# Token rows flipped two groups ahead, a reordered opening, and the last two scatters of a routed expert kernel without a wait between them

**Trace summary.** How to read it: one execution, slowest core, us unless ns; L and a number is a source line. 1 busy time by engine, 2 the same in 40 slices (tenths; PEclk the granted TensorE clock), 3 DMA queues, 4 the chain that set the end, 5 groups by cost and what they waited for, 6 DMA issues and landing times.

```text
span 460.0 us, 15024 instructions
## 1 busy us (share of the span) xinstructions
PE 408.2 (89%) x5132; PEld 376.2 (82%) x5132; DVE 276.4 (60%) x588; ACT 215.6 (47%) x375; POOL 249.6 (54%) x281
## 2 busy tenths in 40 slices
PE   0689699898868998999999999999999999999960
PEld 0457488677658998999999999999999999999950
DVE  2787787787847878655665566564665556433320
ACT  5714465656483532454454544545445455332320
POOL 4777687788675417767776776433323233242221
PEclk9999799999897999899999999999999999999995
DMA  8997161111123345547666566554544411111121
GB/s 275 328 383 264 61 239 48 46 46 58 57 68 93 97 117 165 148 124 180 152 170 153 148 152 160 131 128 117 97 115 111 91 13 20 18 11 23 11 23 12
DMA packets 24476, 53.50 MB, mean 116 GB/s; under 512 B 3622, under 2 KB 12198, under 8 KB 24140
## 3 DMA queue, kind: packets, MB, share of 16 engines
q1 hardware_dynamic: 15580, 36.92, 26.6%
q0 software_dynamic: 8432, 14.56, 15.8%
q10 hardware_dynamic: 432, 1.57, 0.9%
HBM read 46.35 MB, written 8.91 MB: 120 GB/s over the span
## 4 chain that ended last, share of the span: by engine, by line
PE 64%; DVE 12%; issue 8%; POOL 4%; ACT 4%; DMA 3%; SPq 1%; ACTq 0%; DVEq 0%; POOLq 0%
PE bank L1606 40%; PE bank L1622 19%; POOL rstd L441 2%; DMA w_lo<-in_gains 2%; PE bank L1532 2%; DVE area_n L1008 1%; ACT area_n L672 1%; DVE w_hi L1038 1%; DVE stats L1018 1%; PE bank L1662 1%; DVE w_lo L950 1%; DVE area_n L1012 1%; DMA out<-area_n,idx_end 1%; DVE w_lo L1077 1%; ACT w_hi L749 1%
## 5 line engine op out<-in xcount | busy, mean ns | idle before, releaser
L1606 PE MATMUL bank<-area_h,w_hi 128*128 128x128 f16 x2240 | 194.1, 220 | 1.7 <-DVE area_h L1162 1.3
L1606 PEld LDWEIGHTS bank<-area_h,w_hi 128*128 128x128 f16 x2240 | 153.4, 99 | 3.7 <-DVE area_h L1162 1.4
L1606 PE MATMUL bank<-area_h,w_lo 128*128 128x128 f16 x1120 | 155.1, 220 | 0.0
L828 ACT ACTIVATE area_h<-area_h 128x512 f16<-128x512 f32 x70 | 44.1, 630 | 131.4 <-DVE area_h L1205 117.4
L1622 PE MATMUL bank<-w_hi,area_h 128*128 128x256 f16 x560 | 103.0, 273 | 0.6 <-DVE area_h L1210 0.6
L1606 PEld LDWEIGHTS bank<-area_h,w_lo 128*128 128x128 f16 x1120 | 87.0, 99 | 0.0
L1077 DVE SCALAR_TENSOR_TENSOR w_lo<-staged,w_hi (+1 forms) x64 | 62.0, 1008 | 40.7 <-ACT w_hi L730 40.6
L1622 PE MATMUL bank<-w_lo,area_h 128*128 128x256 f16 x280 | 76.3, 273 | 0.0
L635 POOL DMA_INDIRECT out<-area_n,idx_now x33 | 58.7, 1778 | 28.9 <-POOL area_n L629 28.9
L1210 DVE TENSOR_TENSOR area_h<-area_h 128x512 f16<-128x512 f32 x70 | 49.1, 702 | 26.4 <-ACT area_h L828 26.4
L526 POOL DMA_INDIRECT area_x<-c_rows,gather_i x44 | 48.7, 1107 | 24.9 <-issue 23.8
(11 more groups left out here) (223 smaller groups left out, 530.6 us busy)
## 6 DMA issues: line engine op xcount, KB each, us to landing
staged<-in_moe_w SPq DMA_DIRECT2D x56, 384.0 KB
staged<-in_moe_w SPq DMA_DIRECT2D x2, 1536.0 KB, 15.2
c_rows<-w_lo SPq DMA_DIRECT2D x8, 256.0 KB, 2.2
area_h<-in_x SPq DMA_DIRECT2D x1, 1536.0 KB, 19.1
area_x<-in_x_cols SPq DMA_DIRECT2D x5, 256.0 KB, 2.8
w_lo<-in_int_w ACTq DMA_DIRECT2D x1, 768.0 KB, 6.8
w_hi<-in_mlp_w SPq DMA_DIRECT2D x1, 768.0 KB
area_x<-in_x_cols SPq DMA_DIRECT2D x1, 768.0 KB, 21.3
```

The source lines that it names most:

```text
L828: act.activation(h_hi[:, h * HF:(h + 1) * HF, :], hidden[:, h, :].rearrange("p (c n) -> p c n", c=HF), ACT.Copy).then_inc(h_hi_done, 1)
L1606: last = mm(ps[:, f * P:(f + 1) * P], part[:, col:col + P], rows[:, xp * KC + k, :], start=(i == 0), stop=(i == 3 * KC - 1))
```

**Timings so far.**

- time, median of 3 runs: 461.71 us (459.17 to 463.47)
- the profiled execution: time, span: 462.41 us, 460.0 us
- TensorE matmuls busy: 408.2 us, 89% of the span
- VectorE, ScalarE, GpSimd busy: 276.4, 215.6 and 249.6 us
- TensorE's mean granted clock: 0.968 of full speed
- first expert matmul: 142.92 us
- rows of the last slot ready, its scatter's issue: 446.02 us, 448.70 us
- slots computed: 35

**Computes.**

```python
h = _ln(x, pw_g[pathway_ids], pw_b[pathway_ids])
h = _ln(h, cp_g[compartment_ids], cp_b[compartment_ids])
t = _ln(x, tm_g[time_steps], tm_b[time_steps])
m = x + _mlp_ln(memory_state, mem_W1, mem_b1, mem_W2, mem_b2, mem_g, mem_be)[:, None, :]
n = x + _mlp_ln(noise_state, ...)
r = x + _mlp_ln(resource_state, ...)
s = _ln(x, ms_g[scale_type], ms_b[scale_type])
cat = jnp.concatenate([w[0] * h, w[1] * t, w[2] * m, w[3] * n, w[4] * r, w[5] * s], axis=-1)
c = _mlp_ln(cat, int_W1, int_b1, int_W2, int_b2, int_g, int_be)
# experts: E=8, TOP_K=2, H=256, F=1024
topv, topi = jax.lax.top_k(jnp.einsum('bth,eh->bte', c, router_w) + router_b, TOP_K)
gates = jax.nn.softmax(topv, axis=-1)
for e in range(8):
    w = jnp.sum(gates * (topi == e), axis=-1)
    h = silu(c @ gate_w[e].T) * (c @ up_w[e].T)
    acc = acc + (h @ down_w[e].T) * w[..., None]
return x + acc
```

**Modification.**

1. In the groups, TensorE flips the token rows of group g + 2 after the second layer of group g, where it flipped those of group g + 1 at the head of group g; ScalarE evacuates them there. 2. The opening has a new order on all engines: three runs of warming matmuls (20, 16 and 5, where there was one of 2), the side networks and weight remainders ahead of the gains, parts of the table product at another place, the statistics and one-hot columns for later tokens inside group 0, and other places for the row gathers of the pathway table. 3. In the last group the gather of slot 0 is issued ahead of the power step, and pieces of the first experts' weights are split at other places. 4. In the expert slots VectorE makes the low part of the first half before it copies out the next slot's rows. 5. The last expert has at least two slots (one more slot in the bounds of the tables), so that the last two scatters go to different rows of the same expert; the second doesn't wait for the first, and rows past the last token are dropped by a bounds check.

```diff
@@ -35,7 +35,7 @@
 ES, NE = 4, 8
-NSLOT = TOPK * T // P + ES + E - 1
+NSLOT = TOPK * T // P + ES + E
 NS = NSLOT + 1
@@ -200,6 +200,7 @@
         slots_e = sb("slots_e", [P, 4, E], F32)
+        fewest = sb("fewest", [P, E], F32)
         slot_f = sb("slot_f", [P, 8, NS], F32)
@@ -364,7 +365,7 @@
             sp.dma_start(x_sb[:, GT:2 * GT], x_tiles[:, GT:2 * GT]).then_inc(x1_in, 16)
-            for dst, src in ((side_w2, mlp_w2), (side_rows, mlp_rows)):
+            for dst, src in ((side_rows, mlp_rows), (side_w2, mlp_w2)):
                 sp.dma_start(dst[:], src).then_inc(side2_in, 16)
@@ -483,6 +484,8 @@
             const(pool.memset(ones_e[:], 1.0))
+            const(pool.memset(fewest[:, 0:E - 1], float(P)))
+            const(pool.memset(fewest[:, E - 1:], float(2 * P)))
             const(pool.memset(bias_sb[:, 3:6, :, :], 0.0))
@@ -498,7 +501,7 @@
             pool.tensor_copy(ident16[:], ident[:]).then_inc(consts_ready, 1)
-            gather_pw(range(2, 5))
+            gather_pw(range(2, 7))
@@ -530,18 +533,14 @@
                 opening = isinstance(g, int) and g == 0
-                if not opening:
-                    rstd_c_and_x(g - 1, g + 2, g * 2 + 5 if not isinstance(g, int) or g < NG - 1 else g * 2 + 4)
-                if opening:
-                    gather_pw([12])
-                if isinstance(g, int) and g == 1:
-                    gather_pw([14, 15])
-                if has(g - 2):
-                    back_low(g - 2)
                 if not has(g + 1):
...
                     gather_slot(0)
+                if not opening:
+                    rstd_c_and_x(g - 1, g + 2, g * 2 + 5 if not isinstance(g, int) or g < NG - 1 else g * 2 + 4)
+                if has(g - 2):
+                    back_low(g - 2)
                 if has(g - 1):
@@ -555,31 +554,30 @@
                     rstd_h(2)
-                    gather_pw([13])
-            rstd_h(0)
+                    gather_pw([12, 13])
+                if isinstance(g, int) and g == 1:
+                    gather_pw([14, 15])
...
             pool.tensor_tensor(w1x, w1[:, 2], w1[:, 3], ALU.add).then_inc(w1_summed, 1)
+            pool.wait_ge(side_var, 1)
+            pool.tensor_tensor(side_rs[:], side_ve[:], neg_half[0:SB, 0:1], ALU.pow).then_inc(side_rstd, 1)
             pool.wait_ge(w1_summed, 1)
             pool.tensor_tensor(w1x, w1x, w1[:, 4], ALU.add).then_inc(w1_ready, 1)
-            gather_pw([5])
             input_low(0, 0)
             input_low(0, 1)
-            pool.wait_ge(side_var, 1)
-            pool.tensor_tensor(side_rs[:], side_ve[:], neg_half[0:SB, 0:1], ALU.pow).then_inc(side_rstd, 1)
+            rstd_h(0)
+            gather_pw([7])
             rstd_c_and_x(-1, 1, 3)
-            input_low(0, 2)
             pool.wait_ge(w2_in, 32)
...
                 .then_inc(router_ready, 1)
-            gather_pw([6, 7])
+            gather_pw([8])
+            input_low(0, 2)
+            gather_pw([9, 10])
             rstd_h(1)
-            gather_pw([8])
+            gather_pw([11])
             rstd_c_and_x(-1, 2, 5)
-            gather_pw([9, 10, 11])
             groups(pool, group)
@@ -648,10 +646,11 @@
                 pool.wait_ge(end_copied, 1)
-                pool.wait_ge(scattered, (ahead + i) * 16)
+                if i == 0:
+                    pool.wait_ge(scattered, ahead * 16)
                 pool.sem_inc(pool_held, 1)
                 pool.indirect_dma_start(out, bass.IndirectOffsetOnAxis(ap=idx_end[:, i:i + 1], axis=0), y_end[i], None,
-                                        compute_op=ALU.add).then_inc(scattered, 16)
+                                        bounds_check=T - 1, oob_is_err=False, compute_op=ALU.add).then_inc(scattered, 16)
             pool.wait_ge(scattered, (ahead + 2) * 16)
@@ -708,13 +707,6 @@
             act.activation(gains3, gain_f, ACT.Copy).then_inc(gain_part, 1)
-            act.wait_ge(w1_late_in, 16)
-            for i in (2, 3, 4):
-                scale_w1(i)
-            act.wait_ge(gain_rest, 1)
-            for q in (2, 1):
-                act.activation(gains3[32 * q:32 * q + 32], gain_f[32 * q:32 * q + 32], ACT.Copy).then_inc(gain_part, 1)
             act.wait_ge(side_in, 16 * 3)
@@ -722,8 +714,14 @@
                                    bias=cols[:, 2 + 2 * m + k:3 + 2 * m + k]).then_inc(side_silu, 1)
+            act.wait_ge(gain_rest, 1)
+            for q in (2, 1):
+                act.activation(gains3[32 * q:32 * q + 32], gain_f[32 * q:32 * q + 32], ACT.Copy).then_inc(gain_part, 1)
+            act.wait_ge(w1_late_in, 16)
+            for i in (2, 3, 4):
+                scale_w1(i)
             turned_x(0)
-            norm_h(0)
@@ -779,14 +777,14 @@
                 else:
-                    if has(g + 1):
-                        turned_x(g + 1)
+                    if not has(g + 1):
+                        split_high(g - 1)
                     norm_c(g - 1)
...
                     input_high(g + 1, 0, 2)
-                    if has(g + 2):
+                    if has(g + 2) and not opening:
                         norm_x(g + 2)
@@ -795,23 +793,27 @@
                     input_high(g + 1, 2, 3)
+                if not has(g + 1):
+                    split_high(g)
                 if not opening:
...
                     act.wait_ge(hot_ready, 2)
-                if not opening:
+                if not opening and has(g + 1):
                     split_high(g - 1)
                 if has(g + 2):
+                    turned_x(g + 2)
                     norm_h(g + 2)
...
                 else:
-                    for q in (g, NPC, NPC + 1):
+                    for q in (NPC, NPC + 1):
                         split_high(q)
             input_high(0, 0, 2)
+            norm_h(0)
             turned_h(0)
@@ -995,9 +997,8 @@
-            def pathway(g, ranked=-1):
-                rank = has(ranked)
+            def pathway_rows(g, rank=-1):
                 dve.wait_ge(xn_ready, g * GT + GT)
@@ -1006,18 +1007,21 @@
                 v.tensor_tensor(h1, xn, pw[:, ds(g * GT, GT), 0:D], ALU.mult).then_inc(h_step, 1)
-                if rank:
-                    rank_values(ranked)
+                if has(rank):
+                    rank_values(rank)
                 dve.wait_ge(h_step, g * 6 + 1)
                 v.tensor_tensor(h1, h1, pw[:, ds(g * GT, GT), D:2 * D], ALU.add).then_inc(h_step, 1)
-                if rank:
-                    rank_places(ranked)
+            def pathway_variance(g, rank=-1):
+                if has(rank):
+                    rank_places(rank)
                 dve.wait_ge(h_step, g * 6 + 2)
...
                     v.bn_stats(stats[:, 2, j], h1[:, j]).then_inc(h_step, 1)
-                if rank:
-                    rank_top(ranked)
+                if has(rank):
+                    rank_top(rank)
                 dve.wait_ge(h_step, g * 6 + 4)
@@ -1025,6 +1029,10 @@
                 v.tensor_scalar(neg_mean[:, 2], mean_var[:, 2, :, 0], -1.0, None, ALU.mult).then_inc(hvar_ready, 1)
+            def pathway(g, rank=-1):
+                pathway_rows(g, rank)
+                pathway_variance(g, rank)
@@ -1084,33 +1092,30 @@
             norm_x(0)
+            w1_low_parts()
             gain_parts()
-            pathway(0)
             dve.wait_ge(hot_in, 32)
             hot_columns(slice(0, 2 * GW))
+            pathway_rows(0)
             gain_low()
-            w1_low_parts()
+            side_norm()
             gained(0, 0)
             gained(0, 1)
+            pathway_variance(0)
+            side_columns()
             dve.wait_ge(x1_in, 16)
             variance_x_c(1, -1)
-            side_norm()
+            side_bias()
+            norm_x(1)
             gained(0, 2)
-            side_columns()
-            norm_x(1)
-            pathway(1)
-            side_bias()
-            dve.wait_ge(hot2_in, 16)
-            hot_columns(slice(2 * GW, T))
-            dve.wait_ge(x_in, 16)
-            variance_x_c(2, -1)
+            pathway_rows(1)
             dve.wait_ge(table_done, 1)
...
             v.tensor_tensor(table3[64:96], table_f[64:96], table3[64:96], ALU.subtract).then_inc(table_ready, 1)
+            pathway_variance(1)
             dve.sem_inc(topk_step, 6)
@@ -1177,6 +1182,12 @@
                     gained(g + 1, 1)
+                if opening:
+                    dve.wait_ge(x_in, 16)
+                    variance_x_c(2, -1)
+                    dve.wait_ge(hot2_in, 16)
+                    hot_columns(slice(2 * GW, T))
+                    norm_x(2)
                 if has(g + 1) and not has(g + 2):
@@ -1190,9 +1201,10 @@
                 if not has(g + 1):
-                    for q in (g - 1, g, NPC, NPC + 1):
+                    for q in (g - 1, g):
                         split_low(q)
                     rows_out(0, x_first)
+                    split_low(NPC)
@@ -1218,8 +1230,8 @@
                 product(s, 0)
+                low_part(s, 0)
                 rows_out(s + 1)
```

(45 more changed lines are left out.)

**Forecast.** The prediction took TensorE to bound the expert stage and gains to come elsewhere: 6, 3.5, 1.5 and 1.7 us, in sum 12.7, shaded to 12; 461.7 - 12 = 449.7 us, range 443 to 458 us.

**Effect.** The edit cost 1.5% of the run time.

The changed kernel takes 469.79 us (median of 4 runs, 465.45 to 470.17) where the kernel before takes 462.07: a ratio of 1.0151, with a 95% interval of 1.011 to 1.0192. It is slower by 7.7 us by the medians, and by 5 to 9 us by the interval. Its profiled execution took 469.51 us, with a span of 467.6 us, a mean granted clock of 0.956 (0.968 before) and the same 35 slots.

What follows compares the result with a forecast made beforehand.

Steps and rivals of the forecast that it cites:

- the expert stage: Expert slots: bound by TensorE, which hardly waits there; same number of slots, row copy's new place off its path; no gain counted.
- The step on the middle groups: Middle groups: flipping two groups ahead takes flip, evacuation and hops off the ring, about 1.2 us in five groups, 6 us.
- the ring: Middle groups: recurring chain from flip and evacuation through gain product to power steps and back, period 12.9 us.
- The opening: 46 to 58 us, TensorE idle 4.6 us: earlier side products and weight remainders, moved vector passes recover about 3.5 us.
- The start of the experts: 130 to 142 us, TensorE idle 4.1 us: gather 0 ahead of the power step, earlier weight splits give about 1.5 us.
- The end: Last scatter: starts near 447.0 us, about 1 us after its rows are ready, instead of 448.70; 1.7 us sooner.
- The way to a slower kernel: Opening and groups: 41 warming matmuls delay first gains 4 us, period stays 12.9 us, only the tail gains: 464 us.

**Why the prediction was wrong.**

The prediction said 449.7 us (443 to 458), a gain of 12 us; the kernel went from 462.1 to 469.8 us. It failed by two costs that it didn't look for, by a gain in the middle groups that wasn't there, and by an opening that cost time where it was to save some.

**The main cause of the measured outcome** is that the change lengthened the opening of TensorE's program by 39 warming matmuls (41 instead of 2). That moved a point of its program, at which it stands still for nothing that the profile names, to within 6 matmuls of the start of a slot. TensorE stood still for 2.74 and 2.93 us in the expert stage, once 6 matmuls into a slot and once at a slot's head, where the kernel before loses 0.30 us in this way in all; the stretch from the first expert matmul to the last matmul took 306.9 instead of 302.5 us. With 39 matmuls of 16 columns put into the kernel before, at a place where TensorE waits anyway, it took 4.9 us more (461.9 to 466.8 us), and both stalls appeared behind the very same gate and up matmuls, the 1,830th and the 2,688th. Taking the warming matmuls out of the changed kernel took the stalls away and 6.8 us with them by the medians (469.8 to 463.0 us), 5.1 us between the two profiled executions. The prediction put the expert stage at nothing, as its slots and its order on TensorE were untouched: this is the step that failed, and the stage cost 4.4 us. It looked at what TensorE executes and not at where the code lies. That the slot's start matters because a jump leads there is argued from the code (each expert has one slot written out and one in a loop); shown are the place and the price. Also open is the second stall's place, as the idle time that answers to it without the 39 matmuls lies 31 and not 39 matmuls further on.

**The second cost** is a queue that the prediction didn't follow. The gathers of pathway tiles 12, 14 and 15 moved behind other GpSimd work. SyncE waits for all tiles before it issues the copy of x to the output, and the first store of conditioned rows stands behind that copy. The copy left at 71.89 us instead of 59.55, and ScalarE then waited 8.47 us for the store. With the gathers put back alone the changed kernel fell from 469.8 to 463.8 us; with that move alone the kernel before rose by 2.7 us to 464.6. The second layer of group 3 began 9.9 us late (94.19 us), and 6.6 of these went with the gathers put back (87.60 us). The next group followed after 10.6 instead of 12.9 us, so that 4.8 us of the delay were left at the first expert matmul (147.67 us), of which 4.2 went with the gathers put back (143.45 us).

**The step on the middle groups (6 us) was a misread row.** The prediction took the evacuation at 81.29 and 94.20 us, with its period of 12.9 us, for that of the flipped token rows, which the change moves two groups ahead. The line is that of a helper which evacuates the token flip and the pathway flip alike. ScalarE's timeline of the kernel before has both:

```profile
91.11 0.57 ACT L678 ACTIVATE area_n<-bank 128x512 f32<-128x512 f32 x1
92.93 1.02 ACT L740 ACTIVATE area_n<-bank,shift,rstd 128x256 f32<-128x256 f32 x2 [1.25 <-POOL shift L447]
93.84 0.47 ACT L761 ACTIVATE w_lo<-bank,cols 128x256 f32<-128x256 f32 x1
94.20 0.60 ACT L678 ACTIVATE area_n<-bank 128x512 f32<-128x512 f32 x1
...
104.02 0.57 ACT L678 ACTIVATE area_n<-bank 128x512 f32<-128x512 f32 x1
```

The evacuation of the tokens is the one at 91.11 and 104.02 us, done before the ring comes round. The one at 94.20 us, behind the norm of c (line 740) and the silu (line 761), belongs to the pathway rows, and it stayed where it was. So the ring (power step, norm, silu, pathway evacuation, gain product, norm of x, pathway product, statistics, power step) was not shortened at all: its period is 12.98 us after and 12.91 us before, and 12.98 us with both costs undone as well. TensorE's idle share in that stretch was a ceiling for the gain; it was no sign that this edit could reach it.

**The opening (3.5 us)**, where earlier side products and vector passes moved behind group 1's gains were to win back idle time, gained nothing and then cost. The second layer of group 0 starts at 42.14 us (42.49 before) and that of group 1 at 61.71 us (61.21 before). The idle time from 46 to 58 us shrank from 4.6 to 2.1 us, but that from 36 to 46 us grew from 0.6 to 5.5 us, and the granted clock from 46 to 58 us is 0.72 both times, in spite of the warming. With gathers and warming undone, the second layers of groups 1 and 3 lie 25.9 us apart in two traces, where the kernel before has 23.1 us, and group 3's starts at 88.4 and 88.9 us instead of 84.29. The change puts statistics and one-hot columns of later tokens into group 0; whether that or another of its parts costs the time was not tried.

**The start of the experts (1.5 us)**, from an earlier first gather and earlier weight splits, had its mechanism and about its size. The wait of 3.33 us for the first gather became one of 1.88 us for a silu. From the last group's second layer to the first expert matmul the kernel before takes 5.66 us, the changed one 4.33 us, and 4.51 and 2.82 us with gathers and warming undone. The last two differ in the granted clock from 140 to 145 us, 0.57 and 1.00 of full speed. With both undone the first expert matmul still comes no sooner (144.17 and 142.93 us against 142.92), because the opening and the first groups had lost more than 4 us.

**The end (1.7 us)** was right. The last scatter follows the one before by 3.0 instead of 5.1 us, and its issue comes 0.99 us after its rows are ready, where about 1 us was assumed. From the last matmul to the end passes 13.0 us instead of 14.6; with both costs undone it is 13.1 us, and 14.8 us with the one wait put back.

**The way to a slower kernel** was given as 464 us, by the warming matmuls and a period of the groups that stays at 12.9 us. The period did stay, at 12.98 us. The warming matmuls were indeed what cost most, but not by the 4 us of delay in the opening that was named. The second layer of group 0 was 1.4 us sooner with them than without (42.14 against 43.54 us), of which nothing was left at the first expert matmul (147.67 against 146.83); they cost by the place to which they push the code behind them.

**What to carry to other kernels.**

When a change adds or removes instructions ahead of a long unrolled or looped stage, compare that stage's matmul runs before and after for idle time with no releaser, and count the matmuls up to it: if the count shifts by what was added, pad or trim until the point falls well inside a run. When a transfer or gather is moved, follow the engine that waits for it through everything that engine issues afterwards, here a large copy and then a small store on which the ring hung. And before a recurring row is taken for the ring's operation, tell apart the uses of a helper's line by their neighbours in the engine's own timeline. Where the sum of a change is near zero, compare the times of the same step group by group, as a loss in one stretch can hide a gain in another.

**What the runs showed of the hardware.**

Thirty-nine matmuls of 16 columns, all done 7.8 us before TensorE had its first input, made a kernel of 462 us 4.9 us slower. The same point in TensorE's program cost 1.65 to 2.74 us in three kernels where 6 matmuls lay between it and the start of the slot, and 0.17 to 0.30 us in four where 45 did; in a fifth nothing shows. Counted from the start of the slot's first matmul to the matmul behind the idle time, the two are alike: 2.15 to 3.23 us with 6 matmuls in between (308.99 to 311.14 us, 312.12 to 315.35 us), and 2.84 to 2.97 us with 45 (311.62 to 314.46 us, 309.83 to 312.80 us). So something of 2 to 3 us seems to begin at the slot's head, and the matmuls ahead of the point hide it. At the head itself, with none in between, TensorE stood still for 2.57 to 2.93 us. The page's queue row agrees in kind:

```profile
q8 instruction: 24, 0.39, 0.3%
```

There are 24 packets of about 16 KB in the three kernels that have the long stalls, and 23 in the five that don't; the row doesn't say which engine they were for. The Trainium skill, Runtime: NRT & Kernel Launch, section Instruction fetch mechanics, says that an engine's code is refilled in blocks of 16 KiB, or 256 instructions, and that a taken branch out of the loaded window stops execution until its block has come. The traces agree in the size of the packets, 0.39 MB in 24, and in stalls that sit at fixed places of the program; that a branch is what exposes them here was not tried by itself.

At the second stall (389.0 to 391.9 us) of the changed kernel the granted clock also fell: from 385 to 390 us TensorE was busy for 4.0 of 5 us at 1.00, and from 390 to 395 us for 3.1 of 5 us at 0.72. The two other kernels with a stall of 2.6 to 2.7 us there kept 1.00 from 385 to 400 us.

A store of 256 KB was issued 11.6 us later than before (82.86 against 71.26 us) for no reason of its own: it lands in 2.2 us, and stood in SyncE's order behind a copy that waited for a gather.
